# Second attention's head of a four-layer graph network: the low parts of its values move to VectorE and are interleaved with the weighings

## The chip, the cores and the metric

The kernel runs on one core of a Trainium2 chip. The metric is the device time of one launch in microseconds (us), here the median of three runs. Beside them one execution was recorded by the hardware profiler.

## The reference, cut to what matters

Sixteen graphs (batches) of 1024 nodes with 256 features pass four layers; each is `x = x + layer(relu(layernorm(x)), adj)`. The third layer (L2, the second one with attention) is where the change lies:

```python
Wh = (x @ W).reshape(Bx, Nx, H, HEAD_DIM)            # 8 heads of 32
s1 = einsum('bnhd,d->bnh', Wh, a1);  s2 = einsum('bnhd,d->bnh', Wh, a2)
e = s1[:, :, None, :] + s2[:, None, :, :] + edge_emb[edge_types]
e = where(e > 0, e, 0.2 * e);  e = where((adj == 0)[..., None], -1e9, e)
alpha = softmax(e, axis=2)
h = einsum('bijh,bjhd->bihd', alpha, Wh)
```

The score of an edge is a sum of a row term and a column term behind a leaky ReLU. So the weight is one product of exponentials where the sum is positive and another one where it is not. The kernel never builds the 1024x1024 weights: it multiplies Wh by a "small" and by a "big" column weight, sums the small version over all neighbours (the shares), and then, head by head, corrects with the neighbours on the positive side (the picks).

## The kernel before, in words

All 1024 nodes are 8 tiles of 128, and most steps handle a pair of tiles (k = 0 to 3). The engines each run their own program in order and meet at semaphores. One batch follows another.

The head of the second attention runs like this. TensorE multiplies the normalised nodes by the weights and leaves pair k in bank 4 + k of PSUM (`project_pair(2, k, ...)`, L911, semaphore wh_psum). VectorE multiplies each pair by the small weight v2 into smallV (`weigh`, L1185; the tile V in the profile) and by the big weight b2 into bigV (the tile qkparts). Both are float32. TensorE's next products are in float16, so every weighed pair is split into a high and a low part: ScalarE writes the float16 high part (`high`, L600) into partH (profile: adjN), and the low part is the weighed value minus the high part, in float16, in partL (profile: maskN). Before the change GpSimd makes the low parts of pairs 0 and 1, of the small and of the big version (`low` on GpSimd, L488), and VectorE those of pairs 2 and 3 (`low`, L1192). Two narrow columns, the weights themselves, are split in the same way (ScalarE L607 and L609; VectorE L1206 and L1208).

VectorE's order before is: small weighing of pairs 0 to 3, each behind its projection; wait for `lifted` (its own small operation L1179, which makes the big weight); big weighing of pairs 0 to 3; small low parts 2 and 3; both narrow low parts (L1206, L1208); big low parts 2 and 3; then the choices of the heads. For each head these are two operations L1219 and three operations L1227. A choice is a 0/1 mask for TensorE; L1227 takes a step function from ScalarE (L629).

TensorE waits for all small high and low parts and for L1206 before the first share (L917). There are 8 shares of 16 matmuls. Then it makes the picks (L938), 128 matmuls a head, behind the big parts and behind each head's choices. The masks have two buffers, so the choices of head h wait for the picks of head h - 2 (`m_used`). ScalarE copies share t out of PSUM (L616) between its step functions: one L616 after each two L629 for the first eight. SyncE starts to load the next batch's nodes when the big low parts are done.

Of the kernel before, what the change touches and what calls it, by code (L numbers as in the profile page):

```python
# [37 lines left out]
def build_program(nc, x_dram, adj_dram, w, out_dram):  # L38
# [5 lines left out]
    NT = N // P  # L44
    DT = D // P
    H = 8
    HD = D // H
# [16 lines left out]
    HW = HD + 1  # L64
# [5 lines left out]
    with ctx:  # L70
# [97 lines left out]
        with nc.Block() as block:  # L168
# [39 lines left out]
            def _(dve):  # L208
# [20 lines left out]
                for c in range(DT):  # L229
# [13 lines left out]
                 "msg_psum", "msg_hi", "msg_parts", "ones_set", "agg_psum", "upd_psum",  # L243
                 "s_rows", "s_cols", "wh_psum", "gmax_ready", "gmax_spread", "theta_ready", "t2_ready", "s1_row", "s1_out",
                 "exp_ready", "lifted", "small_ready", "big_ready", "small_hi", "big_hi", "den_hi", "den_lo",
                 "small_lo_front", "small_lo_back", "big_lo_front", "big_lo_back",
                 "share_psum", "share_copied", "step_ready", "m_ready", "m_used", "head_psum", "head_read",
                 "hout_ready", "shift0_ready", "shift3_ready", "shift4_ready", "z4_ready", "gamma_done", "y_ready", "y_exp", "x_less_one",
                 "a3_psum", "f3_cols", "wh3_psum", "f3_ready", "a3_ready", "e3_ready", "b3_ready",
# [4 lines left out]
        for L in range(5):  # L254
# [12 lines left out]
            "msg_psum": NT // 2, "msg_hi": NT // 2, "msg_parts": NT // 2, "ones_set": 1, "agg_psum": NT, "upd_psum": NT,  # L267
            "s_rows": NH, "s_cols": 1, "wh_psum": NT // 2, "gmax_ready": 1, "gmax_spread": 1, "theta_ready": 1,
            "t2_ready": 1, "s1_row": NH, "exp_ready": 3, "lifted": 1, "small_ready": NT // 2, "big_ready": NT // 2,
            "small_hi": NT // 2, "big_hi": NT // 2, "den_hi": 2, "den_lo": 2, "small_lo_front": 2, "small_lo_back": 2,  # L270
            "big_lo_front": 2, "big_lo_back": 2, "share_psum": NT, "share_copied": NT, "step_ready": H * PAIRS,
            "m_ready": H * OPS, "m_used": (H - 1) * NT, "head_psum": 2, "head_read": H + 1, "hout_ready": NT // 2,
            "shift0_ready": NT // 2, "shift3_ready": NT // 2, "shift4_ready": NT // 2, "z4_ready": NT,
            "gamma_done": NT // 2, "y_ready": NT // 2, "y_exp": NT // 2, "x_less_one": 2,
# [10 lines left out]
        def at(name, b, count):  # L285

            return b * PER_BATCH[name] + count
# [151 lines left out]
        with nc.Block() as block:  # L439
            @block.sync  # L440
            def _(sp):
                load_nodes(sp, 0)
                load_adjacency(sp, 0)
                stacks_front(sp, 0)
                for b in range(B):
                    sp.wait_ge(S["q_parts"], at("q_parts", b, DT * NH))
                    sp.wait_ge(S["k_parts"], at("k_parts", b, DT * NH))
                    for h in range(HG, H):
                        stack(sp, QP, (QH, QH, QL, QL), h, S[f"query_pairs{h}"])
                        stack(sp, KP, (KH, KL, KH, KL), h, S[f"key_pairs{h}"])  # L450

                    sp.wait_ge(S["s1_row"], at("s1_row", b, NH))
                    sp.dma_start(s1_dram[:, :], s1_rows[0:H, :]).then_inc(S["s1_out"], 16)
                    sp.wait_ge(S["s1_out"], at("s1_out", b, 16))
                    sp.wait_ge(S["agg_psum"], at("agg_psum", b, NT))
                    for h in range(H):
                        sp.dma_start(s1_all[:, h, :], s1_dram[h, :].partition_broadcast(P))\
                            .then_inc(S[f"s1_in{h}"], 16)

                    if b + 1 < B:  # L460
                        sp.wait_ge(S["big_lo_front"], at("big_lo_front", b, 2))
                        sp.wait_ge(S["big_lo_back"], at("big_lo_back", b, 2))
                        load_nodes(sp, b + 1)
                        sp.wait_ge(S["m_ready"], at("m_ready", b, H * OPS))
                        load_adjacency(sp, b + 1)
                        stacks_front(sp, b + 1)
                    out_r = out_dram[b].rearrange("(t p) d -> p t d", p=P)
                    for k in range(NT // 2):
                        sp.wait_ge(S["x_done3"], at("x_done3", b, k + 1))
                        sp.dma_start(out_r[:, 2 * k:2 * k + 2, :], x[:, 2 * k:2 * k + 2, :])\  # L470
                            .then_inc(S["out_written"], 16)
                sp.wait_ge(S["out_written"], at("out_written", B, 0))

            @block.gpsimd
            def _(pool):
                norm_roots(pool, 0, 0)
                add_bias(pool, 0)
                for b in range(B):
                    norm_roots(pool, b, 1)
                    norm_roots(pool, b, 2)  # L480

                    pool.wait_ge(S["ln_x2"], at("ln_x2", b, NT))
                    nc.gpsimd.tensor_tensor(x[:, :, :], x[:, :, :], ones_b[:, :].unsqueeze(1).to_broadcast([P, NT, D]),
                                            ALU.subtract).then_inc(S["x_less_one"], 1)

                    def low(part, whole_part, at, k):
                        two = slice(2 * k, 2 * k + 2)
                        return nc.gpsimd.tensor_tensor(  # L488
                            partL[:, two, :, at:at + HD], whole_part[:, two, :].rearrange("p t (h d) -> p t h d", h=H),
                            partH[:, two, :, at:at + HD], ALU.subtract).then_inc(part, 1)  # L490

                    for k in range(2):
                        pool.wait_ge(S["small_hi"], at("small_hi", b, k + 1))
                        low(S["small_lo_front"], smallV, HW, k)
                    for k in range(2):
                        pool.wait_ge(S["big_hi"], at("big_hi", b, k + 1))
                        low(S["big_lo_front"], bigV, 0, k)

                    def plus_beta(k):
                        two = slice(2 * k, 2 * k + 2)  # L500
                        pool.wait_ge(S["gamma_done"], at("gamma_done", b, k + 1))
                        nc.gpsimd.tensor_tensor(xn[:, two, :], xn[:, two, :],
                                                bet_b[:, :].unsqueeze(1).to_broadcast([P, 2, D]), ALU.add)\
                            .then_inc(S["y_ready"], 1)

                    for k in range(NT // 2 + 2):
                        if k < NT // 2:
                            norm_root(pool, b, 4, k)
                        if k >= 2:
                            plus_beta(k - 2)  # L510
                    norm_roots(pool, b, 3)
                    if b + 1 < B:
                        pool.wait_ge(S["ln_x3"], at("ln_x3", b, NT))
                        norm_roots(pool, b + 1, 0)
                    pool.wait_ge(S["ln_x3"], at("ln_x3", b, NT))
                    nc.gpsimd.tensor_tensor(x[:, :, :], x[:, :, :], ones_b[:, :].unsqueeze(1).to_broadcast([P, NT, D]),
                                            ALU.subtract).then_inc(S["x_less_one"], 1)
                    if b + 1 < B:
                        add_bias(pool, b + 1)
# [185 lines left out]
            def _(pe):  # L705
# [5 lines left out]
                for b in range(B):  # L711
# [212 lines left out]
                    pe.wait_ge(S["t2_ready"], at("t2_ready", b, 1))  # L924
                    pe.wait_ge(S["small_hi"], at("small_hi", b, NT // 2))
                    pe.wait_ge(S["den_hi"], at("den_hi", b, 1))
                    pe.wait_ge(S["small_lo_front"], at("small_lo_front", b, 2))
                    pe.wait_ge(S["small_lo_back"], at("small_lo_back", b, 2))
                    pe.wait_ge(S["den_lo"], at("den_lo", b, 1))
                    for t in range(NT):  # L930
                        if t == 4:
# [11 lines left out]

                    pe.wait_ge(S["big_hi"], at("big_hi", b, NT // 2))
                    pe.wait_ge(S["den_hi"], at("den_hi", b, 2))
                    pe.wait_ge(S["big_lo_front"], at("big_lo_front", b, 2))
                    pe.wait_ge(S["big_lo_back"], at("big_lo_back", b, 2))
                    pe.wait_ge(S["den_lo"], at("den_lo", b, 2))
                    for h in range(H - 1):
                        if h < 4:  # L950
# [66 lines left out]
            def _(dve):  # L1017
# [20 lines left out]
                for b in range(B):  # L1038
# [151 lines left out]
                    def low(done, whole_part, at, k):  # L1190
                        two = slice(2 * k, 2 * k + 2)
                        nc.vector.tensor_tensor(partL[:, two, :, at:at + HD],  # L1192
                                                whole_part[:, two, :].rearrange("p t (h d) -> p t h d", h=H),
                                                partH[:, two, :, at:at + HD], ALU.subtract).then_inc(done, 1)

                    for k in range(NT // 2):
                        dve.wait_ge(S["wh_psum"], at("wh_psum", b, k + 1))
                        weigh(S["small_ready"], smallV, v2, k)
                    dve.wait_ge(S["lifted"], at("lifted", b, 1))
                    for k in range(NT // 2):  # L1200
                        weigh(S["big_ready"], bigV, b2[:, 1, :, :], k)
                    for k in range(2, 4):
                        dve.wait_ge(S["small_hi"], at("small_hi", b, k + 1))
                        low(S["small_lo_back"], smallV, HW, k)
                    dve.wait_ge(S["den_hi"], at("den_hi", b, 2))
                    nc.vector.tensor_tensor(partL[:, :, :, HW + HD], v2[:, :, :], partH[:, :, :, HW + HD], ALU.subtract)\  # L1206
                        .then_inc(S["den_lo"], 1)
                    nc.vector.tensor_tensor(partL[:, :, :, HD], b2[:, 1, :, :], partH[:, :, :, HD], ALU.subtract)\  # L1208
                        .then_inc(S["den_lo"], 1)
                    for k in range(2, 4):  # L1210
                        dve.wait_ge(S["big_hi"], at("big_hi", b, k + 1))
                        low(S["big_lo_back"], bigV, 0, k)

                    def choose_one(h, j):
                        if j == 0:
# [172 lines left out]
```

## Time and profile before

| | |
|---|---|
| median of 3 runs | 5873.01 us (5871.26 to 5876.97) |
| profiled execution, its own time | 5876.31 us |
| its span, first to last instruction | 5874.5 us, mean granted TensorE clock 0.938 |
| busy: TensorE, VectorE, ScalarE, GpSimd | 5057.5, 4840.1, 3755.3, 641.4 us |
| GpSimd's low parts (L488), all 64 | 79.1 us |
| VectorE's low parts of pairs 2 and 3 (L1192), all 64 | min/median/max 1212/1414/1616 ns (small), 669/772/877 ns (big) |

The span is the time from the first to the last instruction; the rest of an execution's own time, 1.8 us here, lies around it. In the profile PE is TensorE, PEld its weight loads, DVE VectorE, ACT ScalarE, POOL GpSimd and SP SyncE. Busy time is no measure of what a change is worth: each of the sixteen batches passes through stages with different limits.

### The profile page before, as it was taken

How to read it: one execution, taken by the hardware profiler on the slowest of the kernel's cores; microseconds unless marked ns; L12 is line 12 of the kernel's file. 1: busy time of each engine (PE TensorE's matmuls, PEld its weight loads, DVE VectorE, ACT ScalarE, POOL GpSimd, SP SyncE). 2: the span in 40 equal slices, each digit the busy share in tenths (PEclk: the TensorE clock that was granted, in tenths of full speed). 3: DMA queues.
4: the chain of work that ended last, by engine and by line, in shares of the span. 5: the costliest groups of instructions: out<-in, count | busy, mean ns of one | idle time of the engine just before them, and what ended most of it. 6: DMA issues, size and time to landing. Idle time of an engine off the chain costs nothing.

```text
span 5874.5 us, 141415 instructions
## 1 busy us (share of the span) xinstructions
PE 5057.5 (86%) x58432; PEld 3924.8 (67%) x58432; DVE 4840.1 (82%) x9555; ACT 3755.3 (64%) x5937; POOL 641.4 (11%) x506
## 2 busy tenths in 40 slices
PE   7979799797997979979799796997979889698896
PEld 4767577675776757757577575776757767577675
DVE  6788887888878888788797887978889787897877
ACT  5567575675756757656576566765667656675655
POOL 0110101102011020110201102001020010100101
PEclk9989899898998989989899898998989989899998
DMA  2110111101111011110111101112011120111100
GB/s 86 37 44 23 66 37 38 51 16 66 37 38 51 16 66 37 38 54 13 66 37 38 57 10 66 37 38 62 5 66 38 38 65 4 63 38 45 58 22 17
DMA packets 124977, 247.59 MB, mean 42 GB/s; under 512 B 23089, under 2 KB 58545, under 8 KB 124337
## 3 DMA queue, kind: packets, MB, share of 16 engines
q1 hardware_dynamic: 122496, 237.59, 12.8%
q8 instruction: 464, 7.60, 0.6%
q14 instruction: 177, 1.44, 0.1%
q10 hardware_dynamic: 1840, 0.96, 0.1%
HBM read 154.05 MB, written 17.30 MB: 29 GB/s over the span
## 4 chain that ended last, share of the span: by engine, by line
PE 72%; DVE 20%; issue 5%; ACT 2%; POOL 1%; DMA 0%; SPq 0%; DVEq 0%; ACTq 0%
PE pair L768 17%; PE pair L787 9%; PE pair L716 8%; PE pair L1004 8%; PE pair L757 7%; PE pair L917 5%; PE pair L938 4%; DVE stats L324 3%; DVE wide L1219 3%; PE pair L805 2%; DVE wide L1227 2%; PE pair L389 2%; PE pair L380 2%; PE pair L855 2%; PE pair L857 2%
## 5 line engine op out<-in xcount | busy, mean ns | idle before, releaser
L1051 DVE CUSTOM_DVE_ANT_0 zbuf<-pair,maskN 128x1024 f32<-128x1024 f32 x1024 | 1252.6, 1223 | 103.6 <-PE pair L757 88.0
L538 ACT ACTIVATE pbuf<-zbuf,nmax 128x1024 f32<-128x1024 f32 x1024 | 1169.5, 1142 | 97.4 <-DVE nmax L1051 97.4
L768 PE MATMUL pair<-identF,pbuf 128*128 128x128 f32 x8192 | 1110.4, 279 | 20.5 <-DVE wide L1060 20.5
L768 PEld LDWEIGHTS pair<-identF,pbuf 128*128 128x128 f32 x8192 | 888.4, 141 | 212.5 <-issue 183.7
L547 ACT ACTIVATE wide<-pair 128x512 f32<-128x512 f32 x1024 | 611.1, 597 | 448.5 <-PE pair L768 422.0
L629 ACT ACTIVATE zbuf<-headpairs,theta 128x1024 bf16<-128x1024 f32 x768 | 823.9, 1148 | 18.7 <-DVE wide L1227 16.9
L1060 DVE COPY wide<-pair 128x512 f32<-128x512 f32 x1024 | 706.8, 690 | 124.5 <-PE pair L768 103.2
L938 PE MATMUL pair<-adjN,wide 128*128 128x66 f16 x8192 | 570.6, 197 | 201.8 <-DVE wide L1227 172.4
L354 POOL TENSOR_TENSOR rstd<-vareps,nhalf 128x2 f32<-128x2 f32 x320 | 253.0, 791 | 4459.9 <-DVE vareps L330 4459.9
L938 PEld LDWEIGHTS pair<-adjN,wide 128*128 128x128 f16 x8192 | 536.8, 100 | 234.6 <-issue 107.3
L787 PE MATMUL pair<-wide,V 128*32 128x128 f32 x16384 | 643.1, 278 | 0.7
L787 PEld LDWEIGHTS pair<-wide,V 128*32 128x32 f32 x16384 | 390.2, 109 | 379.2 <-issue 291.0
L757 PE MATMUL pair<-headpairs 128*128 128x512 f16 x2048 | 609.9, 379 | 20.0 <-issue 16.0
L938 PE MATMUL pair<-maskN,wide 128*128 128x66 f16 x8192 | 568.8, 197 | 0.0
L938 PEld LDWEIGHTS pair<-maskN,wide 128*128 128x128 f16 x8192 | 539.4, 100 | 0.3
L366 PE MATMUL pair<-identF,qkparts 128*128 128x128 f32 x1024 | 178.7, 315 | 393.3 <-ACT qkparts L349 393.3
L1227 DVE TENSOR_TENSOR wide<-zbuf,adjT 128x2048 f16<-128x2048 bf16 x384 | 459.5, 1219 | 59.5 <-ACT zbuf L629 59.5
L1004 PE MATMUL pair<-V,wide 128*128 128x256 f32 x2048 | 467.3, 384 | 35.8 <-DVE V L1354 35.8
L1004 PEld LDWEIGHTS pair<-V,wide 128*128 128x128 f32 x2048 | 390.2, 192 | 119.6 <-issue 70.1
L366 PEld LDWEIGHTS pair<-identF,qkparts 128*128 128x128 f32 x1024 | 129.9, 159 | 443.2 <-ACT qkparts L349 419.2
L917 PE MATMUL pair<-adjN,adjT 128*128 128x264 f16 x1024 | 268.9, 299 | 100.6 <-DVE maskN L1206 100.6
L1219 DVE SCALAR_TENSOR_TENSOR wide<-headpairs,theta,adjT 128x1024 f16<-128x1024 f32 x256 | 316.7, 1278 | 12.4 <-PE pair L938 12.4
(158 smaller groups left out, 8208.8 us busy)
## 6 DMA issues: line engine op xcount, KB each, us to landing
headpairs<-in_adj SPq DMA_DIRECT2D x128, 512.0 KB, 8.0
headpairs<-adjT SPq DMA_DIRECT2D x1024, 64.0 KB, 2.0
headpairs<-s_rows SPq DMA_DIRECT2D x128, 512.0 KB, 7.4
qkparts<-in_x SPq DMA_DIRECT2D x16, 1024.0 KB, 5.5
out<-x SPq DMA_DIRECT2D x64, 256.0 KB, 2.8
w<-in_L_gnn_W SPq DMA_DIRECT2D x2, 256.0 KB, 8.7
s_rows<-qkparts SPq DMA_DIRECT2D x16, 32.0 KB
wq<-in_L_gnn_Wq SPq DMA_DIRECT2D x1, 256.0 KB, 4.8
```

The source lines that it names most:

```text
L538: nc.scalar.activation(pbuf[:, u % 3, :], zbuf[:, u % 3, :], ACT.Exp, bias=nmax[:, u:u + 1], scale=-1.0, accum_out=den[:, HG * g + r:HG * ...
L547: nc.scalar.activation(PT[:, g % 2, r, 4:8, :].rearrange("p t n -> p (t n)"), bank[5], ACT.Copy).then_inc(S["pt_odd"], 1)
L629: last = nc.scalar.activation(step[:, g % 3, q, :], s1_all[:, h, :], ACT.Relu, bias=theta[:, 1, j + q, h:h + 1], scale=STEP)
L757: last = nc.tensor.matmul(pair[u % 2][:, nh * 512:(nh + 1) * 512], QP[:, h, it * P:(it + 1) * P], KP[:, h, nh * 512:(nh + 1) * 512], start ...
L768: last = nc.tensor.transpose(bank[4 + half][:, q * P:(q + 1) * P], pbuf[:, u % 3, j * P:(j + 1) * P], identF[:, :])
L787: last = nc.tensor.matmul(bank[6 + g % 2][r * HD:(r + 1) * HD, 0:P], V[:, j, h * HD:(h + 1) * HD], PT[:, g % 2, r, j, :], start=(j == 0), ...
L917: last = nc.tensor.matmul(bank[t][:, 0:H * HW].rearrange("p (h k) -> p h k", h=H), adjT[:, j, t * P:(t + 1) * P], part[:, j, :, HW:2 * HW] ...
L938: last = nc.tensor.matmul(pair[h % 4][:, t * P:t * P + 2 * HW], chosen[:, h % 2, j, t * P:(t + 1) * P], part[:, j, h, :], start=(j == 0 an ...
L1004: last = nc.tensor.matmul(pair[i // 4][:, (i % 4) * D:(i % 4 + 1) * D], PU[:, j, i * P:(i + 1) * P], V[:, j, :], start=(j == 0 and i % 2 = ...
L1051: nc.vector.tensor_tensor_reduce(out=zbuf[:, u % 3, :], in0=pair[u % 2][:, :], in1=maskN[:, it, :], scale=-1.0, scalar=3e38, op0=ALU.add, ...
L1060: nc.vector.tensor_copy(PT[:, g % 2, r, 0:4, :].rearrange("p t n -> p (t n)"), bank[4])\
L1227: nc.vector.tensor_tensor(chosen[:, h % 2, j:j + 2, :], step[:, g % 3, :, :], adjT[:, j:j + 2, :], ALU.min).then_inc(S["m_ready"], 1)
```

## The change

GpSimd makes no low part any more. VectorE waits for `lifted` first. Then, for each projected pair, it does the small weighing, the big weighing, and the small low part of the pair before. After the last pair come the small low part of pair 3, the two narrow low parts, and all four big low parts. TensorE's and SyncE's waits follow. Four semaphores for front and back halves become two.

```diff
-                        sp.wait_ge(S["big_lo_front"], at("big_lo_front", b, 2))
-                        sp.wait_ge(S["big_lo_back"], at("big_lo_back", b, 2))
+                        sp.wait_ge(S["big_lo"], at("big_lo", b, NT // 2))
...
-                    def low(part, whole_part, at, k):
-                        two = slice(2 * k, 2 * k + 2)
-                        return nc.gpsimd.tensor_tensor(
-                            partL[:, two, :, at:at + HD], whole_part[:, two, :].rearrange("p t (h d) -> p t h d", h=H),
-                            partH[:, two, :, at:at + HD], ALU.subtract).then_inc(part, 1)
-
-                    for k in range(2):
-                        pool.wait_ge(S["small_hi"], at("small_hi", b, k + 1))
-                        low(S["small_lo_front"], smallV, HW, k)
-                    for k in range(2):
-                        pool.wait_ge(S["big_hi"], at("big_hi", b, k + 1))
-                        low(S["big_lo_front"], bigV, 0, k)
...
-                    pe.wait_ge(S["small_lo_front"], at("small_lo_front", b, 2))
-                    pe.wait_ge(S["small_lo_back"], at("small_lo_back", b, 2))
+                    pe.wait_ge(S["small_lo"], at("small_lo", b, NT // 2))
...
-                    pe.wait_ge(S["big_lo_front"], at("big_lo_front", b, 2))
-                    pe.wait_ge(S["big_lo_back"], at("big_lo_back", b, 2))
+                    pe.wait_ge(S["big_lo"], at("big_lo", b, NT // 2))
...
-                    for k in range(NT // 2):
-                        dve.wait_ge(S["wh_psum"], at("wh_psum", b, k + 1))
-                        weigh(S["small_ready"], smallV, v2, k)
                     dve.wait_ge(S["lifted"], at("lifted", b, 1))
-                    for k in range(NT // 2):
-                        weigh(S["big_ready"], bigV, b2[:, 1, :, :], k)
-                    for k in range(2, 4):
-                        dve.wait_ge(S["small_hi"], at("small_hi", b, k + 1))
-                        low(S["small_lo_back"], smallV, HW, k)
+                    for k in range(NT // 2 + 1):
+                        if k < NT // 2:
+                            dve.wait_ge(S["wh_psum"], at("wh_psum", b, k + 1))
+                            weigh(S["small_ready"], smallV, v2, k)
+                            weigh(S["big_ready"], bigV, b2[:, 1, :, :], k)
+                        if k >= 1:
+                            dve.wait_ge(S["small_hi"], at("small_hi", b, k))
+                            low(S["small_lo"], smallV, HW, k - 1)
...
-                    for k in range(2, 4):
+                    for k in range(NT // 2):
                         dve.wait_ge(S["big_hi"], at("big_hi", b, k + 1))
-                        low(S["big_lo_back"], bigV, 0, k)
+                        low(S["big_lo"], bigV, 0, k)
```

## Rows read from the trace of the kernel before

**Rows 1.** The page's busy times, and the span and granted clock of the core.
```profile
PE 5057.5 (86%) x58432; PEld 3924.8 (67%) x58432; DVE 4840.1 (82%) x9555; ACT 3755.3 (64%) x5937; POOL 641.4 (11%) x506
core 0: 5874.5 us, clock 0.938
```
**Rows 2.** Waits (total us, times): who waited for L1206; before L1219; before L1227.
```profile
  PE pair L917: 100.6, 16
...
  PE pair L938: 12.4, 16
...
  ACT zbuf L629: 59.5, 48
```
**Rows 3.** VectorE in time, head of batch 1 (start us, us, operation, count, idle before).
```profile
627.61 0.19 DVE L1179 TENSOR_SCALAR rise<-rise 128x64 f32<-128x64 f32 x1
...
629.49 0.69 DVE L1185 TENSOR_TENSOR V<-pair,v 128x512 f32<-128x512 f32 x1 [1.03 <-PE pair L716]
...
632.94 0.69 DVE L1185 TENSOR_TENSOR V<-pair,v 128x512 f32<-128x512 f32 x1 [1.03 <-PE pair L716]
633.55 2.47 DVE L1185 TENSOR_TENSOR qkparts<-pair,b 128x512 f32<-128x512 f32 x4
635.94 2.75 DVE L1192 TENSOR_TENSOR maskN<-V,adjN 128x512 f16<-128x512 f32 x2
638.61 0.43 DVE L1206 TENSOR_TENSOR maskN<-v,adjN 128x64 f16<-128x64 f32 x1
638.79 0.53 DVE L1208 TENSOR_TENSOR maskN<-b,adjN 128x64 f16<-128x64 f32 x1
638.97 1.46 DVE L1192 TENSOR_TENSOR maskN<-qkparts,adjN 128x512 f16<-128x512 f32 x2
640.36 2.47 DVE L1219 SCALAR_TENSOR_TENSOR wide<-headpairs,theta,adjT 128x1024 f16<-128x1024 f32 x2
```
**Rows 4.** TensorE in time, batch 1: the first share.
```profile
639.19 0.38 PE L917 MATMUL pair<-adjN,adjT 128*128 128x264 f16 x1 [6.29 <-DVE maskN L1206]
```
**Rows 5.** VectorE in time, batch 1: the choices of head 2.
```profile
656.60 2.48 DVE L1219 SCALAR_TENSOR_TENSOR wide<-headpairs,theta,adjT 128x1024 f16<-128x1024 f32 x2 [0.63 <-PE pair L938]
```
**Rows 6.** ScalarE in time, batch 1, from the last small high part on.
```profile
633.67 0.66 ACT L600 ACTIVATE adjN<-V 128x512 f16<-128x512 f32 x1 [1.07 <-DVE V L1185]
...
634.36 0.61 ACT L609 ACTIVATE adjN<-b 128x64 f16<-128x64 f32 x1
634.51 2.44 ACT L600 ACTIVATE adjN<-qkparts 128x512 f16<-128x512 f32 x4
636.86 2.17 ACT L629 ACTIVATE zbuf<-headpairs,theta 128x1024 bf16<-128x1024 f32 x2
642.84 0.39 ACT L616 ACTIVATE pbuf<-pair 128x264 f32<-128x264 f32 x1 [3.81 <-PE pair L917]
...
652.52 2.19 ACT L629 ACTIVATE zbuf<-headpairs,theta 128x1024 bf16<-128x1024 f32 x2
```
**Rows 7.** GpSimd in time, batch 1: its two big low parts.
```profile
635.47 2.66 POOL L488 TENSOR_TENSOR maskN<-qkparts,adjN 128x512 f16<-128x512 f32 x2 [3.38 <-ACT adjN L600]
```
**Rows 8.** Single low parts of batch 0 (min/median/max ns, first and last start).
```profile
L1192 DVE TENSOR_TENSOR maskN<-V,adjN x1: 1614/1614/1614, 275.4 to 275.4; 128x512 f16<-128x512 f32 x1
...
L488 POOL TENSOR_TENSOR maskN<-qkparts,adjN x1: 1568/1568/1568, 274.9 to 274.9; 128x512 f16<-128x512 f32 x1
```
**Rows 9.** Windows, batches 1 and 9: busy by engine, then granted clock, DMA share, GB/s.
```profile
634.00:636.00 2.00, 0.00 (x0) 0.00 (x0) 2.00 (x5) 2.00 (x6) 0.53 (x1) 0.94 0.98 375
...
3554.00:3556.00 2.00, 0.93 (x5) 0.66 (x6) 2.00 (x5) 0.91 (x1) 0.02 (x1) 0.54 0.00 0
```
**Rows 10.** VectorE in time, batch 9: last small weighing, L1206, choices of head 2.
```profile
3548.82 0.69 DVE L1185 TENSOR_TENSOR V<-pair,v 128x512 f32<-128x512 f32 x1 [1.04 <-PE pair L716]
...
3554.49 0.43 DVE L1206 TENSOR_TENSOR maskN<-v,adjN 128x64 f16<-128x64 f32 x1
...
3573.65 2.48 DVE L1219 SCALAR_TENSOR_TENSOR wide<-headpairs,theta,adjT 128x1024 f16<-128x1024 f32 x2 [1.09 <-PE pair L938]
```

More of the change, by code:

```diff
@@ L245, in build_program @@
                  "exp_ready", "lifted", "small_ready", "big_ready", "small_hi", "big_hi", "den_hi", "den_lo",
-                 "small_lo_front", "small_lo_back", "big_lo_front", "big_lo_back",
+                 "small_lo", "big_lo",
                  "share_psum", "share_copied", "step_ready", "m_ready", "m_used", "head_psum", "head_read",
@@ L269, in build_program @@
             "t2_ready": 1, "s1_row": NH, "exp_ready": 3, "lifted": 1, "small_ready": NT // 2, "big_ready": NT // 2,
-            "small_hi": NT // 2, "big_hi": NT // 2, "den_hi": 2, "den_lo": 2, "small_lo_front": 2, "small_lo_back": 2,
-            "big_lo_front": 2, "big_lo_back": 2, "share_psum": NT, "share_copied": NT, "step_ready": H * PAIRS,
+            "small_hi": NT // 2, "big_hi": NT // 2, "den_hi": 2, "den_lo": 2, "small_lo": NT // 2, "big_lo": NT // 2,
+            "share_psum": NT, "share_copied": NT, "step_ready": H * PAIRS,
             "m_ready": H * OPS, "m_used": (H - 1) * NT, "head_psum": 2, "head_read": H + 1, "hout_ready": NT // 2,
```

## The prediction, made before the changed kernel ran

> **What bounds the kernel now.** The page comes first. TensorE, VectorE and ScalarE are all busy for much of the span and GpSimd for 11% [rows 1]. So 79 us less on GpSimd is worth nothing by itself; what counts is who waits for the low parts. The waits say that TensorE stands 100.6 us, in 16 pieces of 6.29 us, before its first share, released by L1206 [rows 2]. That is once a batch. The timeline of batch 1 shows the gap: the last projected pair is there at 632.94, and from then on VectorE works without a pause through the big weighings, two small low parts and the narrow one, which starts at 638.61 [rows 3]; the first share starts at 639.19, 0.58 later [rows 4]. The reader should see that VectorE had idled 1.03 us before each of the last three small weighings [rows 3], and then carries all its work behind the last projection.
>
> Then: does an earlier first share arrive at the end of the stage? VectorE waits for a pick before the choices of head 2, once in each batch (12.4 us, 16 times) [rows 2]. In batch 1 it waits 0.63 us, until 656.60 [rows 5]. From 639.19 to there the set-up is TensorE's chain: 8 shares and the first 16 picks, all behind the first share. ScalarE is tied to it too: it stood 3.81 us until the first share could be copied at 642.84 [rows 6], and VectorE's 59.5 us of waits for step functions [rows 2] follow from that. After 656.60 the head phase runs on VectorE's own work, and everything later stands behind it. So I read batch time as following the first share.
>
> **The change, part by part, in batch 1.** First the unit prices. A weighing or a low part takes about 0.69 us alone, but back to back they start closer: four big weighings start at 633.55 and the next operation at 635.94, 0.60 each [rows 3]. The small low part's price is the disputed one. Rows of VectorE show 1614 ns for one [rows 8] and 2.75 us for two [rows 3]. But GpSimd's two big low parts run 635.47 to 638.13 [rows 7], over both, and VectorE's second one ends at 638.69, 0.56 us after GpSimd's end. In batch 0 it is the same: GpSimd's ends at 274.9 + 1.57 = 276.5, VectorE's at 275.4 + 1.61 = 277.0 [rows 8]. So the long ones stood and waited for GpSimd, and the work itself is short. The last big low parts, with GpSimd done, take 640.36 - 638.97 = 1.39 for two, the first of them still behind the narrow parts [rows 3]; that is 0.79 and 0.60. Bounds for a small low part beside no GpSimd work: 0.56 below, 1.61 above. I take 0.60, since nothing runs on GpSimd there after the change and the row of the same shape (big) says so.
>
> The Trainium skill says why, on the page "SBUF — State Buffer", section "Who interferes with whom": a VectorE instruction with two inputs in SBUF and a GpSimd instruction that reads SBUF use one shared read interface, and the second to issue blocks fully until the first ends. The trace agrees, by the 0.56 us above. By that rule the price is 0.6 and by the bare row it would be 1.2 to 1.6; the rivals below work the latter out.
>
> Now VectorE's new order. `lifted` is done at 627.61 + 0.19 = 627.80, so the first weighing comes some 0.05 us later than it could, before 629.49 the next pair isn't there [rows 3]: nothing. Small and big weighing of pair 0 take 1.2 us and lie in that idle time. From pair 1 on each round is three operations, 1.8 us, against 1.725 us between projections (629.49 to 632.94 is two of them) [rows 3]. So from 629.49 VectorE has no gap: 629.49 + 3 x 1.8 + 0.6 = 635.49 for the first narrow low part (round 3's small weighing at 633.09 is 0.15 later than before). Before it was 638.61: 3.12 us earlier.
>
> Who could hold it? The wait for the last small high part: ScalarE gives it 1.4 us after that weighing's start (633.67 + 0.66 - 632.94) [rows 3, 6], so at 634.48; VectorE comes at 634.89. The wait for both narrow high parts: ScalarE ends the second 1.30 us after it starts the last small high part (634.36 + 0.61 - 633.67) [rows 6], so at 633.81 + 1.30 = 635.11; VectorE comes at 635.49. Both waits have 0.4 us of cover; if that is gone, it is paid one for one. Queued behind either wait are VectorE's low parts, and TensorE waits for them.
>
> The big low parts are now four: 635.49 + 0.36 (the two narrow ones) + 0.79 + 3 x 0.60 = 638.44 for the first choices, against 640.36: 1.92 us earlier. Their high parts start on ScalarE at about 634.65, 0.6 apart, so none is late. This is less than 3.12, and does it bind? From the first choices to the choices of head 2 VectorE has 4 x 1.2 + 6 x 1.14 = 11.7 us of work for heads 0 and 1, which would end at 650.2, and it is free until 653.5. So it doesn't. SyncE's load of the next nodes starts 1.9 us earlier, on transfers that nobody waits for here. GpSimd comes earlier to its next wait.
>
> The path: first share at 635.49 + 0.58 = 636.07 instead of 639.19; ScalarE's first share copy 3.12 earlier, at 639.7, while its own work allows 639.2 (step function 636.86 + 2.17 [rows 6], some 0.15 later now); choices of head 2 at 653.5. That is 3.12 us a batch, 16 x 3.12 = 50 us.
>
> **TensorE's clock.** In batch 1 the granted clock was still full after the last projection and fell to the half level (1.2 GHz) at about 635.76 (0.94 over 634 to 636) [rows 9], 2.8 us after TensorE stopped; it came back some 3.4 us after the restart. In batch 9 it fell 5.3 us after TensorE stopped (0.54 over 3554 to 3556 [rows 9], stop at 3548.82 [rows 10]). Of the 16 batches 12 are like batch 1 (2.0 to 2.8 us) and 4 like batch 9 (4.4 to 5.3). With a restart 3.1 us after the stop the 12 would still meet a half clock, and the 4 may keep more of the full one. The distance from L1206 to the choices of head 2 is 656.60 - 638.61 = 17.99 us in batch 1 and 19.16 in batch 9 [rows 3, 5, 10], a difference that the longer half-clock stretch makes; the mean of all 16 lies near 18.2 (11 waits of 0.63 and 5 of 1.09 make the 12.4 us of [rows 2]). Without any half clock ScalarE bounds it: step function ready at 654.71 [rows 6], less 3.12 and less another 0.5 of its idle time, then one choice of 1.2 us, gives 16.9 us. So the mean after can lie between 16.9 and 19.2, worth -21 to +15 us over 16 batches. I take 17.9, hence -5.
>
> **Sum.** 50 + 5 = 55 us. The profiled execution took 5876.3 us (5874.5 span and 1.8 around it), so 5821 for one like it; the median of the runs lies 3.3 us lower, and from it the sum gives 5818. I forecast 5818 us.
>
> **Rivals.**
> - The gain is capped by VectorE's own queue: only the 1.92 us by which its choices start earlier arrive, 16 x 1.92 = 31 us, 5842. For it: VectorE is gapless from 656.60 on. Against it: it waits for TensorE at that very point in all 16 batches [rows 2].
> - The small low part is slow by itself, 1.2 us: rounds of 2.35, narrow part at 629.49 + 3 x 2.35 + 1.15 = 637.7, 0.9 earlier, -15 us, 5858. Against it: the 0.56 us after GpSimd's end, twice.
> - Slower than before: the 1.61 of [rows 8] is the price without GpSimd too. Place: VectorE's queue between the weighings. Rounds of 1.2 + 1.55 = 2.75 delay the last small weighing to 634.99 and the narrow part to 639.29, 0.7 later than before, +11 us, 5884. It decides from a price of 1.38 us, where 3.6 + 4 x 1.38 reaches 638.61.
> - The clock turns wholly one way: every batch keeps the full clock, -50 - 21, 5802; or every batch is like batch 9, -50 + 15, 5838. For it: the restart now falls close to the moments at which the clock fell. Against it: those moments differ from batch to batch.
>
> **How the numbers follow.** Forecast 0.72, with its own range 5806 to 5832; clock one way 0.14 (0.06 for 5802, 0.08 for 5838); capped 0.06; slow low part 0.03; slower 0.03; what is left, 0.02, is no change. A range from 5801 to 5843 holds these but for about 1 in 10, and takes the bounds of the clock term. A measurement of this kernel can tell about 0.2%, 12 us, from no change. Faster by more: 0.94; within: 0.03; slower: 0.03.
>
> **What would show it.** Right: TensorE's wait before the first share near 3.1 us a batch (some 51 us in all); L1192 with 8 operations a batch at 0.6 to 0.7 us, small ones as short as big ones; the waits of L1185 for projections near 0 after the second pair; the wait of L1219 for a pick still there. Wrong: small low parts over 1.2 us, waits on L600 or L609 in VectorE's queue, or L1219 without its wait and the choices only 1.9 us earlier.

## The result, and the profile after

The changed kernel takes 5822.02 us (median of 4 runs, 5806.12 to 5826.10), the kernel before 5874.07 us beside it: a ratio of 0.9904 with a 95% interval of 0.9890 to 0.9918 (an estimate from the single executions; the plain quotient of the medians is 0.9911, and the ratios below also differ a little from the quotients of their medians). In later runs beside the experiments it was 0.9909 (0.9892 to 0.9925). The forecast was 5818 us. The profiled execution took 5826.1 us, with a span 50.2 us shorter than before. One of the four executions of small_first_split (below) took 17274 us, about three times the others, for a cause that isn't known, and its row leaves it out.

First the page and the core's clock of the changed kernel, against [rows 1]:

```profile
PE 5053.6 (87%) x58432; PEld 3927.0 (67%) x58432; DVE 4851.3 (83%) x9619; ACT 3755.0 (64%) x5937; POOL 562.8 (10%) x442
core 0: 5824.3 us, clock 0.941
```

GpSimd lost 64 instructions and 79 us, VectorE gained 64 and only 11 us: most of the price of its new low parts is what its old ones no longer wait. The waits, against [rows 2], in the same order (who waited for the narrow low part; before the choices; before L1211, which was L1227):

```profile
  PE pair L903: 50.8, 16
...
  PE pair L923: 11.8, 15
...
L1211 DVE TENSOR_TENSOR wide<-zbuf,adjT 128x2048 f16<-128x2048 bf16 x384 | 458.9, 1220 | 38.5 <-ACT zbuf L615 38.5
```

TensorE's wait fell from 6.29 to 3.17 us a batch, 49.8 us in all. The wait for a pick is still there, in 15 batches of 16. The low parts by form, and VectorE in the head of batch 1, against [rows 3] (start us, us, operation, count, idle before):

```profile
L1176 DVE TENSOR_TENSOR maskN<-V,adjN x64: 683/687/693, 264.5 to 5681.9; 128x512 f16<-128x512 f32 x64
```
```profile
619.53 0.69 DVE L1169 TENSOR_TENSOR V<-pair,v 128x512 f32<-128x512 f32 x1
620.14 0.68 DVE L1169 TENSOR_TENSOR qkparts<-pair,b 128x512 f32<-128x512 f32 x1
621.19 0.69 DVE L1169 TENSOR_TENSOR V<-pair,v 128x512 f32<-128x512 f32 x1 [0.36 <-PE pair L702]
...
624.79 0.69 DVE L1169 TENSOR_TENSOR V<-pair,v 128x512 f32<-128x512 f32 x1
625.39 0.68 DVE L1169 TENSOR_TENSOR qkparts<-pair,b 128x512 f32<-128x512 f32 x1
625.99 1.29 DVE L1176 TENSOR_TENSOR maskN<-V,adjN 128x512 f16<-128x512 f32 x2
627.19 0.44 DVE L1190 TENSOR_TENSOR maskN<-v,adjN 128x64 f16<-128x64 f32 x1
627.37 0.55 DVE L1192 TENSOR_TENSOR maskN<-b,adjN 128x64 f16<-128x64 f32 x1
627.56 2.68 DVE L1176 TENSOR_TENSOR maskN<-qkparts,adjN 128x512 f16<-128x512 f32 x4
630.15 2.48 DVE L1203 SCALAR_TENSOR_TENSOR wide<-headpairs,theta,adjT 128x1024 f16<-128x1024 f32 x2
```

No small low part takes over 0.693 us (before: 1.212 to 1.616); the big ones take 0.677 to 0.890. Two rounds take 624.79 - 621.19 = 3.60 us, and from the last small weighing to the narrow part it is 2.40 us, where it was 638.61 - 632.94 = 5.67 [rows 3]. There is no gap on VectorE behind either wait for ScalarE. TensorE and the choices of head 2, against [rows 4, 5]:

```profile
627.78 0.38 PE L903 MATMUL pair<-adjN,adjT 128*128 128x264 f16 x1 [3.17 <-DVE maskN L1190]
```
```profile
645.05 1.29 DVE L1203 SCALAR_TENSOR_TENSOR wide<-headpairs,theta,adjT 128x1024 f16<-128x1024 f32 x1 [0.63 <-PE pair L923]
```

**Where the 50.2 us lie.** I cut each batch in two at the last small weighing and at the choices of head 2. The "stretch" runs from the first to the second (in batch 1: 645.05 - 624.79 = 20.26 us; before 656.60 - 632.94 = 23.66). The "rest" runs from there to the last small weighing of the next batch, where nothing was changed but the rounds ahead of that weighing. They make it start 0.56 us after the start of the last projection's last matmul, before 0.42, so that about 2.4 us of the 16 stretches have only moved into the other columns. Taken from that matmul on, the same 16 distances sum to 389.2 us before and 336.0 after, 53.2 less.

| us | 16 stretches | 15 rests | before the first | after the last |
|---|---|---|---|---|
| before | 382.5 | 5097.7 | 271.3 | 123.0 |
| changed | 327.0 | 5106.4 | 266.9 | 124.0 |
| difference | -55.5 | +8.7 | -4.4 | +1.0 |

So the stretch gave 55.5 us, and the rest took some back. The rests are 338 to 345 us in all kernels here. What they differ with is TensorE's clock just ahead of the head. In the kernels before and after, a rest is 337.9 to 338.3 us long where the 23 us ahead of the last small weighing hold no half clock (seven rests), 339.0 to 339.9 where they hold 3.4 us of it (thirteen), 341.7 to 342.3 with 6.8 us (nine) and 343.4 with 10.2 us (one). Over the 15 rests that is 51.2 us of half clock before and 64.8 after. Windows (busy by engine, then granted clock, DMA share, GB/s) of the changed kernel ahead of batch 1, whose rest was 337.9 us, and of an experiment (the order alone, below), whose rest was 341.7 us:

```profile
610.00:614.00 4.00, 3.75 (x28) 2.96 (x28) 1.41 (x3) 1.54 (x3) 3.15 (x2) 1.00 0.01 4
614.00:618.00 4.00, 3.25 (x18) 2.10 (x17) 1.75 (x10) 0.59 (x1) 1.86 (x1) 1.00 0.06 8
618.00:622.00 4.00, 4.00 (x20) 3.54 (x19) 2.95 (x11) 1.29 (x5) 0.00 (x0) 1.00 0.83 225
```
```profile
618.00:622.00 4.00, 4.00 (x11) 1.03 (x10) 0.68 (x1) 0.55 (x2) 3.25 (x1) 0.60 0.00 0
622.00:626.00 4.00, 3.33 (x20) 2.95 (x20) 2.30 (x13) 1.00 (x4) 0.00 (x0) 0.93 0.15 23
626.00:630.00 4.00, 4.00 (x13) 3.28 (x12) 1.75 (x5) 0.79 (x2) 1.14 (x1) 0.62 1.00 305
```

There TensorE makes the score products and the projections, and VectorE waits for them. The same work costs some 4 us more with 6.8 us of half clock in it, and up to 7 us more with 13.7 us of it (344.9 us, in the order alone), and where the clock falls differs from batch to batch. The four executions of the changed kernel, 20 us apart, fit this: the mean granted clock was 0.941 in the slowest and 0.945 in the fastest.

### The profile page after: what moved, and what is told of

Same layout as the page of the kernel before. It is cut to its first block, busy times and chain, and to the rows that moved or that the text cites. A ratio compares the mean times of both kernels' runs of the same rounds, so it can differ in the third digit from the quotient of the medians.

```text
span 5824.3 us, 141416 instructions
## 1 busy us (share of the span) xinstructions
PE 5053.6 (87%) x58432; PEld 3927.0 (67%) x58432; DVE 4851.3 (83%) x9619; ACT 3755.0 (64%) x5937; POOL 562.8 (10%) x442
## 4 chain that ended last, share of the span: by engine, by line
PE 72%; DVE 20%; issue 5%; ACT 2%; POOL 1%; DMA 0%; SPq 0%; DVEq 0%; ACTq 0%
PE pair L754 17%; PE pair L773 9%; PE pair L988 8%; PE pair L702 7%; PE pair L743 7%; PE pair L903 5%; PE pair L923 4%; DVE stats L324 3%; DVE wide L1203 3%; PE pair L791 2%; DVE wide L1211 2%; PE pair L380 2%; PE pair L389 2%; PE pair L841 2%; PE pair L843 2%
## 5 line engine op out<-in xcount | busy, mean ns | idle before, releaser
L1211 DVE TENSOR_TENSOR wide<-zbuf,adjT 128x2048 f16<-128x2048 bf16 x384 | 458.9, 1220 | 38.5 <-ACT zbuf L615 38.5
```

What stands on the lines that cost most here:

```text
L1211: nc.vector.tensor_tensor(chosen[:, h % 2, j:j + 2, :], step[:, g % 3, :, :], adjT[:, j:j + 2, :], ALU.min).then_inc(S["m_ready"], 1)
```

## The experiments

| kernel | median us | ratio to before (95%) | 16 stretches | 15 rests |
|---|---|---|---|---|
| move_only | 5872.7 | 0.9991 (0.9983 to 1.0000) | 378.8 | 5090.7 |
| order_only | 5838.4 | 0.9928 (0.9915 to 0.9942) | 323.4 | 5120.8 |
| order_again | 5830.8 | 0.9926 (0.9914 to 0.9939) | 323.6 | 5116.3 |
| order_late | 5847.3 | 0.9948 (0.9935 to 0.9961) | 360.2 | 5093.4 |
| extra_before | 5842.1 | 0.9944 (0.9931 to 0.9956) | 354.7 | 5095.2 |
| extra_after | 5820.3 | 0.9911 (0.9899 to 0.9924) | 323.0 | 5100.4 |
| after_again | 5823.3 | 0.9909 (0.9892 to 0.9925) | 322.4 | 5106.8 |
| warm | 5804.7 | 0.9879 (0.9864 to 0.9895) | 304.5 | 5121.2 |
| small_first | 5821.4 | 0.9903 (0.9888 to 0.9918) | 310.0 | 5113.0 |
| small_first_split | 5807.1 | 0.9877 (0.9857 to 0.9896) | 299.8 | 5109.4 |
| split_again | 5801.4 | 0.9873 (0.9859 to 0.9887) | 299.9 | 5102.3 |

The last two columns are of the profiled execution, summed like those above.

**The move alone (move_only).** All low parts on VectorE, the old order:

```diff
-                    for k in range(2, 4):
+                    for k in range(NT // 2):
                         dve.wait_ge(S["small_hi"], at("small_hi", b, k + 1))
-                        low(S["small_lo_back"], smallV, HW, k)
+                        low(S["small_lo"], smallV, HW, k)
```

> All eight low parts of each kind on VectorE, but in the old order (four small weighings, four big ones, four small low parts, the narrow ones, four big low parts). My theory: a low part costs 0.60 us on VectorE once GpSimd is quiet, so two more of them cost 1.2 us and the two that stood waiting for GpSimd give back 1.5. The narrow low part starts 5.4 us after the last small weighing instead of 5.67, TensorE's wait before the first share goes from 6.29 to 6.0 us: 16 x 0.27 = 4 us faster than before, about 5870. Rival (relieving GpSimd is what pays, the order is only tidier): most of the 52 us appear here, about 5825. Rival (a small low part costs 1.2 us by itself): 1.9 us later a batch, about 5904.

Measured 0.9991. The narrow part comes 5.40 us after the last small weighing, and TensorE's wait is 96.4 us / 16 = 6.03. So relieving GpSimd is worth about the 4 us that were worked out: 3.7 us in the stretches, while the total is at the edge of what can be told from no change. In VectorE's timeline of batch 1 four small low parts take what two took (all 64 take 0.681 to 0.689 us), with the order as it was:

```profile
636.33 2.49 DVE L1176 TENSOR_TENSOR maskN<-V,adjN 128x512 f16<-128x512 f32 x4
```

**The order alone (order_only, order_again).** The weighings pair by pair, GpSimd keeps its low parts:

```diff
+                    dve.wait_ge(S["lifted"], at("lifted", b, 1))
                     for k in range(NT // 2):
                         dve.wait_ge(S["wh_psum"], at("wh_psum", b, k + 1))
                         weigh(S["small_ready"], smallV, v2, k)
-                    dve.wait_ge(S["lifted"], at("lifted", b, 1))
-                    for k in range(NT // 2):
                         weigh(S["big_ready"], bigV, b2[:, 1, :, :], k)
```

> VectorE waits for lifted and takes the small and the big weighing pair by pair, but GpSimd keeps the low parts of pairs 0 and 1. By counting 0.60 us an operation alone, the narrow low part would start 2.4 us after the last small weighing, as in the changed kernel, and the gain would be the same 50 us (5822). If VectorE's two-input operations and GpSimd's low parts exclude each other, GpSimd's first big low part, which now starts about when the small low parts end, holds the narrow low part until it is done, 3.3 to 3.6 us after the last small weighing: 2.1 to 2.4 us earlier than before instead of 3.27, 34 to 39 us faster, 5835 to 5840; the narrow low part, normally 0.43 us, then shows over 1 us. Rival (the order alone does nothing, GpSimd's load was the cause): 5870 or more.

The total fell in the range given, by luck: the stretches gave 59.1 us, as much as in the changed kernel, and the longer rests took 23.1 back. The reason given is wrong. The narrow part is not held:

```profile
634.50 1.29 DVE L1192 TENSOR_TENSOR maskN<-V,adjN 128x512 f16<-128x512 f32 x2
635.70 0.44 DVE L1205 TENSOR_TENSOR maskN<-v,adjN 128x64 f16<-128x64 f32 x1
635.88 1.39 DVE L1207 TENSOR_TENSOR maskN<-b,adjN 128x64 f16<-128x64 f32 x1
637.02 2.22 DVE L1192 TENSOR_TENSOR maskN<-qkparts,adjN 128x512 f16<-128x512 f32 x2
```

GpSimd starts at 635.83, 0.13 us after L1205; the next narrow part (1.39 us) and the big low parts take the blow, where VectorE has slack. TensorE's wait is 3.03 us, even less than in the changed kernel. So the order alone gives all of the stretch's gain. What the order alone lacks against the changed kernel lies in the rests, and this was asked again:

> The order alone once more. In its first profile the stretch from the last small weighing to the choices of head 2 took 323.4 us over the 16 batches, no more than in the changed kernel (327.0 and 322.4), yet the execution was 15 us longer: 5121 us against 5106 us lay in the 15 stretches from there to the next head, where the code is the same, with more half-clock time just ahead of the head (106 us against 68 and 72). If that is how this kernel always falls: again about 5838 and again 5115 us or more there. If it was chance: 5822 to 5830, and the 15 stretches near 5105.

The rests came out at 5116 us and the ratio again at 0.9926, while the median, 5830.8 us, lay between the two forecasts. By two profiles of each kernel, the same work takes 10 to 14 us more in the rests, with 106 and 78 us of half clock in the 23 us ahead of the heads, against 68 and 72 us. The intervals of the ratios overlap a little with those of the changed kernel. Whether this belongs to the kernel (where each batch meets the clock's moments) or is chance isn't settled.

**GpSimd in the way (order_late).** VectorE's last small low part is made twice, so that the narrow part meets GpSimd at work:

```diff
                         dve.wait_ge(S["small_hi"], at("small_hi", b, k + 1))
+                        if k == 3:
+                            again(smallV, HW, k)
                         low(S["small_lo_back"], smallV, HW, k)
```

> The order alone, with VectorE's last small low part made twice, so that its narrow low part comes 0.74 us later, when GpSimd's first big low part is already running (it started 2.54 us after the last small weighing). If the two exclude each other, the narrow part, 0.44 us before, shows 0.9 to 1.0 us, and TensorE's wait before the first share rises by about 1.2 us, from 3.03 to 4.2. Without exclusion it rises by the 0.74 alone, to 3.8. The total: 12 to 19 us more than the order alone by the stretch, and as much as 15 us to either side by TensorE's clock.

```profile
L1214 DVE TENSOR_TENSOR maskN<-v,adjN x16: 1373/1376/1380, 274.1 to 5705.1; 128x64 f16<-128x64 f32 x16
```
```profile
635.59 2.80 POOL L488 TENSOR_TENSOR maskN<-qkparts,adjN 128x512 f16<-128x512 f32 x2 [3.39 <-ACT adjN L600]
```

An operation of 0.44 us takes 1.38 us in all sixteen batches, more than the 0.9 to 1.0 expected, probably since GpSimd's operation had itself been held: it starts at 635.59, beside VectorE's last small low part (635.58 to 636.27). The 64-column operation grew by 0.94 us, and the 512-column one of before by as much (1.61 less 0.69), so what is added is a wait and not a slower rate. TensorE's wait rose to 75.1 / 16 = 4.69 us, by 1.66. Exclusion is shown; its price was set too low. The stretches grew by 36.8 us over the order alone (12 to 19 expected), 26.6 of them by this wait, with 102 us of half clock in them against 55; the rests were 23 to 27 us shorter, and the total rose by only 9 to 16 us.

**The same work ahead of and behind the narrow part (extra_before, extra_after).** In the changed kernel the last small, or the last big, low part is made three times:

```diff
                             dve.wait_ge(S["small_hi"], at("small_hi", b, k))
+                            if k == NT // 2:
+                                again(smallV, HW, k - 1)
+                                again(smallV, HW, k - 1)
                             low(S["small_lo"], smallV, HW, k - 1)
...
                         dve.wait_ge(S["big_hi"], at("big_hi", b, k + 1))
+                        if k == NT // 2 - 1:
+                            again(bigV, 0, k)
+                            again(bigV, 0, k)
                         low(S["big_lo"], bigV, 0, k)
```

> The changed kernel with the last small low part made three times, one after the other, so that VectorE has about 1.5 us more work AHEAD of the narrow low part (values unchanged). My theory, the path goes through the first share: TensorE's wait before the first share goes from 3.17 to 4.65 us and the time rises by 16 x 1.5 = 24 us over the changed kernel, to about 5846. Rival (VectorE's queue up to the choices is the path): also +24. It is told apart by its twin with the same work behind the narrow part.

> The changed kernel with the last BIG low part made three times: the same 1.5 us more work for VectorE, but behind the narrow low part, ahead of the first choices. My theory: VectorE has 3 us of slack between the choices of head 0 and those of head 2 (it waits for step functions and for a pick), so TensorE's first share doesn't move and the time stays within 3 us of the changed kernel, about 5822 to 5825. Rival (VectorE's queue is the path): 5846. If the slack is only the 0.63 us of the wait for a pick, +0.9 a batch, 5836.

Ahead: 5842.1 us, some 20 us over the changed kernel (24 expected), the wait 74.1 / 16 = 4.63 us, the stretches 28 to 32 us longer. Behind: 5820.3 us, the stretches 323.0 against 327.0 and 322.4 us. The path goes through the first share, and VectorE's slack behind it is at least the 1.46 us that were added there (from the first big low part to the first choices VectorE takes 4.05 us in batch 1, and 2.59 in the changed kernel). The rival of a gain capped by VectorE's queue is out.

**The clock (warm).** In the changed kernel, ahead of TensorE's wait:

```diff
+                    for i in range(22):
+                        nc.tensor.matmul(bank[0][:, 0:H * HW], adjT[:, i % NT, 0:P], adjT[:, i % NT, 0:H * HW],
+                                         start=True, stop=True)
                     pe.wait_ge(S["small_hi"], at("small_hi", b, NT // 2))
```

> The changed kernel with 22 more matmuls of TensorE between the last projection and the wait for the small parts, about 2.6 us at full clock, whose result nobody reads. They end before the parts are there, so nothing waits for them; they only keep TensorE at work. Theory: the clock stays full at the start of the shares, the stretch from the last small weighing to the choices of head 2 falls from 20.2 us on average to the 19.0 us that the few batches without a half clock show, 16 x 1.2 to 1.4 = 19 to 23 us, 5800 to 5804, and VectorE's wait for a pick there goes. Rival (the half clock only fills time that ScalarE and VectorE need anyway): 5822.

Its matmuls (the window shows 21 of the 22) and the first share, and for contrast the clock of the changed kernel at its first shares:

```profile
267.73 2.53 PE L912 MATMUL pair<-adjT 128*128 128x264 f16 x21
270.95 0.28 PE L903 MATMUL pair<-adjN,adjT 128*128 128x264 f16 x1 [0.70 <-DVE maskN L1193]
```
```profile
626.00:628.00 2.00, 0.22 (x2) 0.17 (x3) 2.00 (x6) 2.00 (x6) 0.00 (x0) 0.87 1.00 397
628.00:630.00 2.00, 2.00 (x11) 1.33 (x10) 2.00 (x4) 2.00 (x4) 0.00 (x0) 0.50 1.01 414
```

All 16 stretches take 19.0 us, the value of the one batch of the changed kernel (13) that had no half clock, and VectorE no longer waits for a pick. The half clock there costs 18 to 22 us over the launch. By the ratios, matmuls that nobody needs make the kernel 0.3% faster, 5804.7 us where 5800 to 5804 was expected, though the two intervals still overlap at their ends. The profiled execution, 5819.6 us, was the slowest of four (the others took 5802.9 to 5806.5): its rests are 14 to 15 us longer than the changed kernel's, with 96 us of half clock ahead of the heads against 68 and 72. Whether the extra matmuls have to do with that isn't known.

**Better ones (after_again, small_first, small_first_split, split_again).** In small_first the narrow small parts come early and the last big weighing last; in small_first_split TensorE also waits pair by pair within share 0 (the hunks that move the narrow low part are left out here):

```diff
+                    act.wait_ge(S["exp_ready"], at("exp_ready", b, 3))
+                    nc.scalar.activation(partH[:, :, :, HW + HD], v2[:, :, :], ACT.Copy).then_inc(S["den_hi"], 1)
                     for k in range(NT // 2):
                         act.wait_ge(S["small_ready"], at("small_ready", b, k + 1))
...
-                            weigh(S["big_ready"], bigV, b2[:, 1, :, :], k)
+                        if k < NT // 2 - 1:
+                            weigh(S["big_ready"], bigV, b2[:, 1, :, :], k)
...
+                    weigh(S["big_ready"], bigV, b2[:, 1, :, :], NT // 2 - 1)
...
                         for j in range(NT):
+                            if t == 0 and j % 2 == 0:
+                                pe.wait_ge(S["small_lo"], at("small_lo", b, j // 2 + 1))
...
-                    pe.wait_ge(S["small_hi"], at("small_hi", b, NT // 2))
                     pe.wait_ge(S["den_hi"], at("den_hi", b, 1))
-                    pe.wait_ge(S["small_lo"], at("small_lo", b, NT // 2))
```

> The changed kernel once more, beside the two that follow, so that they are compared on the same chip. Expected: 0.990 of the kernel before, about 5822, each execution within some 12 us of it, since TensorE's clock falls and rises at other points from execution to execution.

> What still stands before the first share in the changed kernel are VectorE operations that TensorE does not need for it. Here the narrow small high part is made before the weighed pairs on ScalarE, its low part early on VectorE, and the last big weighing behind the last small low part. Theory: the last small low part then ends about 0.55 us earlier relative to the last small weighing and TensorE starts 0.15 us behind it: its wait falls from 3.17 to about 2.6 us, 16 x 0.55 = 9 us less than the changed kernel, 5813. The wait for the last small high part now ends last. Rival (the share copies and step functions of ScalarE already bound the way to the choices of head 2): 5822.

> As small_first, and TensorE waits for the small low parts pair by pair within share 0 instead of for all of them before it. It can take 8 to 12 of share 0's 16 matmuls as the parts come, and it is never idle for 3 us, so the clock may stay full. Theory: TensorE is then no longer the last one at the choices of head 2; the bound is ScalarE (step functions and share copies), which I put at 16.9 us behind the narrow part in place of 17.9: another 16 x 0.5 to 1.3 us, that is 5792 to 5805, with the half clock gone from most of these stretches and VectorE's wait for a pick before head 2 gone or shorter. Rival (the matmuls taken early save nothing, since the rest still waits for the last pair and share 0 is only one of eight): like small_first, 5813.

> The best version so far once more, for a firmer ratio: 0.986 to 0.989 of the kernel before, about 5800 to 5810; every stretch from the last small weighing to the choices of head 2 again at 18.7 us.

small_first shortens TensorE's wait to 45.0 / 16 = 2.81 us (2.6 was expected) and the stretches by 12 to 17 us. About 4 of these have only moved: the last small weighing comes 0.27 us later behind its projection than in the changed kernel, since the narrow low part now lies ahead of it. The total, 5821.4 us, doesn't show the rest; it is the rival's 5822 and not the 5813 of the theory, the rests being 6 us longer (4 of them those that moved). With the split waits no wait is longer than 0.6 us, and neither a pick nor the clock holds VectorE:

```profile
PE pair L906 <- DVE maskN L1177: 11.6, 32, 0.6
L1208 DVE SCALAR_TENSOR_TENSOR wide<-headpairs,theta,adjT 128x1024 f16<-128x1024 f32 x256 | 316.6, 1278 | 0.0
```

All stretches take 18.7 to 18.8 us, twice, and none holds a half clock. It is among the fastest: 0.9873 and 0.9877 of the kernel before (warm: 0.9879), some 15 to 22 us less than the changed one. The first total, 5807.1 us, lay just above the 5792 to 5805 expected. Taken from the last projection's last matmul, as above, the 16 distances sum to 336.0 and 331.5 us in the changed kernel, 323.4 in small_first, 313.2 and 313.3 with the split waits, and 313.5 in warm. So the split waits gain no more than the useless matmuls do: with the clock kept full, TensorE's earlier start adds nothing here.

## Why the prediction was right

- **The gap and who ends it.** 3.12 us a batch were worked out, from 6.29 to 3.17; the trace has 3.17.
- **The price of a small low part**, 0.60 us start to start: two rounds at 3.60 us, no small low part over 0.693 us. That the long rows of before stood waiting for GpSimd is shown by move_only, where the old order without GpSimd has them at 0.68 us, and by order_late, where a 0.44 us operation becomes 1.38 beside GpSimd. What the page "SBUF — State Buffer" of the Trainium skill (section "Who interferes with whom") says of two such instructions, that the second to issue waits until the first ends, holds in this case. Both rivals with a slow low part are out.
- **Nothing else binds.** The rounds' 0.15 us delay, the waits for ScalarE without a gap, the choices 1.9 us earlier without effect: as worked out, and shown by extra_after.
- **The clock term** was taken as -5 us with -21 to +15 as bounds. By its own measure, the mean distance from the narrow part to the choices of head 2, it was -3 us in the first profile (18.24 to 18.04 us) and -8 in the other (17.75). The bound without half clock was put at 16.9 us (its own terms add up to 16.8); batch 13 has 4976.50 - 4959.88 = 16.6. By warm the term could have been some 20 us more.
- **The term that was missing** is the half clock just ahead of the head, most of the +8.7 us in the rests and of the -4.4 before the first (there 13.7 us of half clock before, 3.4 after), in the profile of the changed kernel. The prediction looked at the clock only where the change is. The range had room for it. The 3.12 us a batch were worked out; that the total came within 4 us of the forecast is partly luck, since executions of this one kernel lie 20 us apart.

## What to carry to other kernels

When several engines prepare operands for TensorE, write down what VectorE still has to do behind the last projection and fill its earlier gaps with that work: the order alone gave 0.7% of the 0.9% and all that the stretch gained, the move of work off GpSimd alone about 4 us. Read a long VectorE row beside a GpSimd row before taking it as a price: what counts is when it ends after the other. And where TensorE waits for operands that come piece by piece, let it wait for each piece: here that kept the clock full, and gained as much as the useless matmuls did, without them. And when stretches are compared between kernels, start them at an event that the edit can't move: one that it delays makes the stretch look better than it is.

## What the runs showed of the hardware that was not expected

- Twenty-two useless matmuls in a 3.2 us wait kept the granted clock up (no half clock in any of the sixteen stretches, 51 to 65 us of it without them) and took 18 to 22 us out of them.
- A 64-column VectorE operation with two inputs in SBUF took 1.38 us in place of 0.44 in all 16 batches when GpSimd's low part ran beside it, while weighings (one input in PSUM) that overlapped GpSimd's low parts in the kernel before kept their 0.69 us.
- Identical code between two heads took 338 to 345 us by where the clock fell, enough to hide the gain of 8 to 13 us that small_first has from its last projection on.
